# A selective scan: how sixteen states' inputs and products are shared among TensorE, GpSimd and VectorE

## What was changed

TensorE makes the inputs of 11 states instead of 8 and GpSimd of 5 (0, 3, 6, 9, 12) instead of 8. VectorE multiplies four states by C instead of six, GpSimd twelve instead of ten. A TensorE input, which was 8 matmuls of 128 by 128 on 128 columns, becomes 8 blocks of four quarters, 32 matmuls of 64 by 64 on 64 columns. A block is now every eighth position instead of 128 adjacent ones, so the matmul writes PSUM, and the transposes read SBUF, with a stride of 8 elements. The diagonals are 64 columns wide; they live in a ring of 14 (`NR`) and ScalarE builds them earlier, spread over the chunk ahead. There are four rate buffers for TensorE units instead of two (`ND`). GpSimd's wait for a free input buffer is written for the new order of states.

```diff
--- before.py
+++ after.py
@@ -502,9 +502,9 @@
     nc.all_engine_barrier()
 
 
-BY_TENSOR = tuple(range(1, NST, 2))
-BY_GPSIMD = tuple(range(0, NST, 2))
-VECTOR_STATES = (2, 3, 6, 10, 12, 14)
+BY_GPSIMD = tuple(range(0, NST, 3))[:5]
+BY_TENSOR = tuple(n for n in range(NST) if n not in BY_GPSIMD)
+VECTOR_STATES = (2, 6, 10, 14)
 POOL_STATES = tuple(n for n in range(NST) if n not in VECTOR_STATES)
 HALF = 64
 BLOCKS = CK // 128
@@ -519,8 +519,9 @@
         def sb(name, shape, dt=FP32):
             return ctx.enter_context(nc.sbuf_tensor("b_" + name, shape, dt))
 
-        NS, NI, ND, NH = 2, 3, 2, 7
+        NS, NI, ND, NH = 2, 3, 4, 7
         NT_S, NP_S = len(BY_TENSOR), len(BY_GPSIMD)
+        NR = NT_S + 3
         CHUNKS = SEQ * NC
         GROUPS = CHUNKS * EB
         UNITS = GROUPS * NST
@@ -528,7 +529,7 @@
 
 
 
-        TURN_X, TURN_B = 12, 6
+        TURN_X, TURN_B = 10, 6
         TURN_B_IN = EB - 2
         Y_AT = 4
 
@@ -538,7 +539,8 @@
         diag_d = sb("diag_d", [128, EB, 128])
         sel = sb("sel", [128, len(VECTOR_STATES), HALF], BF16)
         b_row = sb("b_row", [128, NP_S, CK])
-        diag_b = sb("diag_b", [128, NT_S, CK])
+        two_ident = sb("two_ident", [128, HALF])
+        diag_b = sb("diag_b", [128, NR, BLOCKS, HALF])
         dtx_t = sb("dtx_t", [128, 2, CK])
         b_t = sb("b_t", [128, BLOCKS, NST])
         inp = sb("inp", [128, NI, CK])
@@ -552,7 +554,7 @@
         p_y = ctx.enter_context(nc.psum_tensor("b_p_y", [128, 2, TT], FP32))
 
         s = {k: sem("b_" + k) for k in (
-            "a_exp", "a_neg", "made", "ident", "sel", "kept_zeroed", "kept_loaded", "diag_d", "xs", "c1",
+            "a_exp", "a_neg", "made", "ident", "two_ident", "sel", "kept_zeroed", "kept_loaded", "diag_d", "xs", "c1",
             "b_turn", "b_t", "diag_b", "x_turn", "dtx_t", "spread", "decay", "input_pool", "input_pe", "scan",
             "product_dve", "product_pool", "summed", "skip", "carried", "y_out", "sp_go")}
         b_loaded = [sem(f"b_row{n}") for n in BY_GPSIMD]
@@ -575,12 +577,14 @@
         vector_units = [u for u in range(UNITS) if not by_pool(u)]
         vector_turn = {u: i for i, u in enumerate(vector_units)}
         pool_turn = {u: i for i, u in enumerate(u for u in range(UNITS) if by_pool(u))}
-        tensor_turn = {u: i for i, u in enumerate(u for u in range(UNITS) if by_tensor(u))}
-        gpsimd_turn = {u: i for i, u in enumerate(u for u in range(UNITS) if not by_tensor(u))}
+        tensor_units = [u for u in range(UNITS) if by_tensor(u)]
+        gpsimd_units = [u for u in range(UNITS) if not by_tensor(u)]
+        tensor_turn = {u: i for i, u in enumerate(tensor_units)}
+        gpsimd_turn = {u: i for i, u in enumerate(gpsimd_units)}
 
         def build_step(c, k):
 
-            return 2 * k - 3 if c == 0 else (c * EB - 1) * NST + 3 + 13 * k // 5
+            return k + k // 3 - 3 if c == 0 else (c - 1) * CARRIES + 24 + 33 * k // 10
 
         builds = {build_step(c, k): (c, k) for c in range(CHUNKS) for k in range(NT_S)}
 
@@ -610,6 +614,12 @@
         def block_of(b):
 
             return slice(b * 128, (b + 1) * 128)
+
+        def steps_of(b, i=None):
+
+
+            first, last = (0, CK) if i is None else (i * TT, (i + 1) * TT)
+            return slice(first + b, last, BLOCKS)
 
         def part(dram, g):
 
@@ -700,7 +710,7 @@
                     pool.wait_ge(b_loaded[i], (chunk_of(u) + 1) * 16)
                 turn = gpsimd_turn[u]
                 if turn >= NI:
-                    pool.wait_ge(s["scan"], u - 2 * NI + 1)
+                    pool.wait_ge(s["scan"], gpsimd_units[turn - NI] + 1)
                 pool.tensor_tensor(inp[:, turn % NI, :], dtx[:, g % 2, :], b_row[:, i, :], ALU.mult
                                    ).then_inc(s["input_pool"], 1)
 
@@ -743,11 +753,13 @@
                 if k == 0 and part == 0:
                     act.wait_ge(s["b_t"], c + 1)
                     if c == 0:
-                        act.wait_ge(s["ident"], 1)
-                if c and part == 0:
-                    act.wait_ge(s["input_pe"], tensor_turn[(c * EB - 1) * NST + n] + 1)
+                        act.wait_ge(s["two_ident"], 2)
+                i = c * NT_S + k
+                if i >= NR and part == 0:
+                    old, k_old = (i - NR) // NT_S, (i - NR) % NT_S
+                    act.wait_ge(s["input_pe"], tensor_turn[(old * EB + EB - 1) * NST + BY_TENSOR[k_old]] + 1)
                 for b in range(part * BLOCKS // 2, (part + 1) * BLOCKS // 2):
-                    ins = act.activation(diag_b[:, k, block_of(b)], ident[:, :], ACT.Copy, scale=b_t[:, b, n:n + 1])
+                    ins = act.activation(diag_b[:, i % NR, b, :], two_ident[:, :], ACT.Copy, scale=b_t[:, b, n:n + 1])
                 ins.then_inc(s["diag_b"], 1)
 
             def make_decay(u):
@@ -755,7 +767,8 @@
                 if n == 0:
                     act.wait_ge(s[f"dt{g % 2}"], (g // 2 + 1) * 16)
                 if by_tensor(u):
-                    wait(act, "scan", u - 2 * ND + 1)
+                    if tensor_turn[u] >= ND:
+                        act.wait_ge(s["scan"], tensor_units[tensor_turn[u] - ND] + 1)
                     out = decay[:, tensor_turn[u] % ND, :]
                 else:
                     wait(act, "scan", u - NS + 1)
@@ -777,7 +790,7 @@
             turned_x(0)
             for u in range(-3, UNITS + Y_AT + 1):
                 g, n = u // NST, u % NST
-                for part_of in range(2):
+                for part_of in (1, 0):
                     if u - part_of in builds:
                         c, k = builds[u - part_of]
                         make_diagonals(c, k, part_of)
@@ -802,6 +815,8 @@
                 dve.tensor_copy(sel[:, i, :], pick_row[:, n:n + 1].broadcast_to([128, HALF])).then_inc(s["sel"], 1)
             dve.wait_ge(s["a_loaded"], 32)
             dve.wait_ge(s["ident"], 1)
+            for i in range(2):
+                dve.tensor_copy(two_ident[half(i), :], ident[half(i), half(i)]).then_inc(s["two_ident"], 1)
             for e in range(EB):
                 dve.tensor_scalar(diag_d[:, e, :], ident[:, :], dsk[:, e:e + 1], None, ALU.mult).then_inc(s["diag_d"], 1)
             for tile in kept.zeroed:
@@ -839,14 +854,14 @@
                 pe.wait_ge(s["b_rows"], (c + 1) * 16)
                 to = p_y[:, 0, :] if c == 0 else p_c
                 for b in range(BLOCKS):
-                    mm = pe.transpose(to[:, b * NST:(b + 1) * NST], b_rows[:, block_of(b)], ident[0:NST, 0:NST])
+                    mm = pe.transpose(to[:, b * NST:(b + 1) * NST], b_rows[:, steps_of(b)], ident[0:NST, 0:NST])
                 mm.then_inc(s["b_turn"], 1)
 
             def turn_x(g):
 
                 pe.wait_ge(s[f"dtx{g % 2}"], (g // 2 + 1) * 16)
                 for b in range(BLOCKS):
-                    mm = pe.transpose(p_c[:, block_of(b)], dtx[:, g % 2, block_of(b)], ident[:, :])
+                    mm = pe.transpose(p_c[:, block_of(b)], dtx[:, g % 2, steps_of(b)], ident[:, :])
                 mm.then_inc(s["x_turn"], 1)
 
             def make_input(u):
@@ -857,8 +872,10 @@
                     pe.wait_ge(s["diag_b"], built(chunk_of(u), k))
                 wait(pe, "scan", u - NS + 1)
                 for b in range(BLOCKS):
-                    mm = pe.matmul(p_op[:, u % NS, block_of(b)], dtx_t[:, g % 2, block_of(b)], diag_b[:, k, block_of(b)],
-                                   start=True, stop=True)
+                    for i, j, _ in quarters:
+                        mm = pe.matmul(p_op[half(j), u % NS, steps_of(b, i)],
+                                       dtx_t[half(i), g % 2, b * 128 + j * HALF:b * 128 + (j + 1) * HALF],
+                                       diag_b[half(i), (chunk_of(u) * NT_S + k) % NR, b, :], start=True, stop=True)
                 mm.then_inc(s["input_pe"], 1)
 
             def spread(u):
```

## What the kernel has to compute

```python
def step(h, inp):
    dt_t, B_t, C_t, x_t = inp
    h = jnp.exp(dt_t[:, :, None] * A) * h + (dt_t * x_t)[:, :, None] * B_t[:, None, :]
    y_t = jnp.einsum('ben,bn->be', h, C_t)
    return (h, y_t)
h0 = jnp.zeros((Bb, D_INNER, D_STATE), x.dtype)
xs = (dt.transpose(1, 0, 2), Bm.transpose(1, 0, 2), Cm.transpose(1, 0, 2), xr.transpose(1, 0, 2))
_, ys = jax.lax.scan(step, h0, xs)
y = ys.transpose(1, 0, 2) + xr * D
```

## Baseline

| | before |
|---|---|
| time, median of 3 runs | 2497.54 us |
| profiled execution, its own time | 2508.26 us |
| span of its slowest core (core 2) | 2506.4 us |
| PE / PEld busy | 2056.0 us (82%) / 1098.2 us (44%) |
| DVE busy | 1779.8 us (71%) |
| ACT busy | 1157.0 us (46%) |
| POOL busy | 1154.4 us (46%) |
| instructions | 31177, of them 11878 matmuls |

### Its profile

The page is one execution under the profiler, slowest core; times in us unless marked ns, Lnnn a source line. Parts: engine busy times, 40 slices in busy tenths (PEclk is TensorE's granted clock), DMA queues, the critical chain, the costliest instruction groups (busy, mean ns, idle before and its releaser), DMA issues. The chain is left out here.

```text
span 2506.4 us, 31177 instructions; the slowest of 8 cores (2477.7 to 2506.4 us)
## 1 busy us (share of the span) xinstructions
PE 2056.0 (82%) x11878; PEld 1098.2 (44%) x11878; DVE 1779.8 (71%) x1525; ACT 1157.0 (46%) x1874; POOL 1154.4 (46%) x572
## 2 busy tenths in 40 slices
PE   7986368788778888878775749849999999999998
PEld 3332134444444444545443214414333332567776
DVE  1898269999999999999997457761666662134443
ACT  3664356656575757574753020011144546044443
POOL 0242169999999999999996012222200000000000
PEclk9898679999999999999999867875899999589999
DMA  2367973627181617171712956610000000000000
GB/s 62 101 239 235 236 149 95 188 58 198 44 204 43 213 43 206 51 205 51 202 35 55 309 108 105 97 21 0 0 1 1 1 1 1 1 1 7 8 1 13
DMA packets 113763, 224.77 MB, mean 90 GB/s; under 512 B 43744, under 2 KB 48912, under 8 KB 113232
## 3 DMA queue, kind: packets, MB, share of 16 engines
q1 hardware_dynamic: 113616, 222.78, 33.8%
HBM read 151.73 MB, written 71.01 MB: 89 GB/s over the span
## 5 line engine op out<-in xcount | busy, mean ns | idle before, releaser
L714 POOL TENSOR_TENSOR b_hid<-b_hid,b_c_row 128x1024 f32<-128x1024 f32 x240 | 566.2, 2366 | 50.5 <-ACT b_carry L767 29.5
L860 PE MATMUL b_p_op<-b_diag_b,b_dtx_t 128*128 128x128 f32 x3072 | 396.9, 283 | 165.1 <-DVE b_hid L821 156.9
L860 PEld LDWEIGHTS b_p_op<-b_diag_b,b_dtx_t 128*128 128x128 f32 x3072 | 362.1, 194 | 329.3 <-DVE b_hid L821 184.4
L704 POOL TENSOR_TENSOR b_inp<-ahead_room,b_b_row 128x1024 f32<-128x1024 f32 x192 | 454.5, 2367 | 8.9 <-DMA b_b_row<-row_scratch 8.9
L899 PE MATMUL b_p_y<-b_hid,kept_ident 64*64 64x512 f32 x3072 | 373.2, 596 | 7.1 <-POOL b_hid L714 6.2
L821 DVE TENSOR_TENSOR_SCAN b_hid<-b_decay,b_carry,b_p_op 128x1024 f32<-128x1024 f32 x144 | 336.0, 2333 | 2.7 <-PE b_p_op L860 1.5
L821 DVE TENSOR_TENSOR_SCAN b_hid<-b_p_op,b_carry,b_inp 128x1024 f32<-128x1024 f32 x144 | 336.4, 2336 | 0.0
L767 ACT ACTIVATE b_carry<-b_hid 128x1 f32<-128x1 f32 x384 | 76.3, 199 | 336.1 <-DVE b_hid L821 332.4
L1615 DVE TENSOR_REDUCE g_part_max<-g_p_s 128x1 f32<-128x1024 f32 x128 | 155.4, 1221 | 98.2 <-PE g_p_s L1722 97.2
L763 ACT ACTIVATE b_decay<-ahead_room,ahead_a_neg 128x1024 f32<-128x1024 f32 x192 | 217.7, 1134 | 0.0
L763 ACT ACTIVATE b_p_op<-ahead_room,ahead_a_neg 128x1024 f32<-128x1024 f32 x192 | 211.6, 1102 | 0.1
(11 more groups left out here) (215 smaller groups left out, 2995.3 us busy)
## 6 DMA issues: line engine op xcount, KB each, us to landing
b_c_row<-row_scratch SPq DMA_DIRECT2D x80, 512.0 KB, 16.7
b_b_row<-row_scratch SPq DMA_DIRECT2D x64, 512.0 KB, 16.7
xs_scratch<-a_xs SPq DMA_DIRECT2D x16, 768.0 KB, 5.7
dt_scratch<-a_dt SPq DMA_DIRECT2D x16, 768.0 KB, 7.0
dtx_scratch<-a_dtx SPq DMA_DIRECT2D x16, 768.0 KB, 5.8
ahead_room<-dt_scratch SPq DMA_DIRECT2D x24, 512.0 KB, 3.6
ahead_room<-dtx_scratch SPq DMA_DIRECT2D x24, 512.0 KB, 3.6
ahead_room<-xs_scratch SPq DMA_DIRECT2D x24, 512.0 KB, 5.5
```

The lines of the kernel that those rows point to most:

```text
L704: pool.tensor_tensor(inp[:, turn % NI, :], dtx[:, g % 2, :], b_row[:, i, :], ALU.mult).then_inc(s["input_pool"], 1)
L714: pool.tensor_tensor(h, h, c_row[:, i, :], ALU.mult).then_inc(s["product_pool"], 1)
L860: mm = pe.matmul(p_op[:, u % NS, block_of(b)], dtx_t[:, g % 2, block_of(b)], diag_b[:, k, block_of(b)], start=True, stop=True)
```

## On the chip

Run time went up by 4.0%.

| | before | after |
|---|---|---|
| time, median | 2497.54 us | 2601.13 us |
| ratio (95% interval) | | 1.0401 (1.0377 to 1.0426) |
| span of the slowest core | 2506.4 us | 2599.3 us |
| scan stage, first to last scan on VectorE | 1055 us | 1163 us |
| VectorE idle in it | 29.6 us | 193.0 us |

The kernel is 4% slower.

The account below looks back on a forecast made before the run. The prediction took VectorE to bound the scan stage, with a floor of 42.2 us a group after the change. 2497.5 us before, less 57 for products, plus 10 for waits, gave 2450 us, range 2435 to 2600.

Parts of the forecast that it names:

- VectorE's gain: Scan stage: two products fewer on VectorE save 2.39 us in each of 24 groups, 57 us in all.
- The rate of the quarters: TensorE in the scan: an input of 64 matmuls of 64x64 takes 1.8 us, against 2.05 us before.
- the break-even: TensorE in the scan: at 2.3 us an input, the change would neither gain nor lose time.
- strongest way to slower: TensorE in the scan becomes the limit at 50.5 us a group; kernel about 2640 us; chance of slower 0.31.
- Its first arm: TensorE's inputs: load and matmul pairs come at 45 ns sustained, so an input costs 2.9 us.
- Its other arm: TensorE's inputs: its sequencer starves on four times as many input instructions, so an input costs 2.9 us.
- the term for waits: Scan stage: three inputs of four now follow one another directly, for which 10 us in all was allowed.
- the sum of work: Scan stage, per group: VectorE 42.2 us, GpSimd 40.2, TensorE 38.4; VectorE's saving is 57 us in all.

## Afterwards

### Why the prediction was wrong

The prediction was 2450 us with a range of 2435 to 2600, and faster with a chance of 0.64. The kernel took 2601.13 us.

**The main cause is a wait between two engines' program orders.** In a group's 16 steps, ScalarE's copy of the transposed dt x out of PSUM went from step 12 to step 10, while TensorE's wait for it follows the vector state ahead of state 10, and so moved to iteration 8 when states 3 and 12 were taken from VectorE. TensorE stood still until the scan of state 9 was over, and VectorE then waited about 5.4 us in each of 23 groups and 4.5 us at a like copy (that of B) in each of 7 chunks, 157 of its 188 us of waits for inputs of TensorE. Moving the two copies to TensorE's steps brought the changed kernel from 2601 to 2501 us. Making the copies equally late in the kernel before, with nothing else changed, made that kernel 125 us slower.

**VectorE's gain was right.** The forecast was 57 us from two products fewer in each group; VectorE's busy time in the scan fell from 1025.4 to 970.0 us, 55 us.

**The rate of the quarters was right in kind and mis-sized.** The prediction put an input made of quarters at 1.8 us, with the break-even at 2.3. An undisturbed input of 64 matmuls with 64 loads takes 1.16 us in the trace, and the next operation starts 0.98 us behind its start (the median of 182 in the changed kernel at full clock, 0.93 to 1.11). Two rows of the kernel with its copies moved:

```profile
776.11 1.16 PE L876 MATMUL b_p_op<-b_diag_b,b_dtx_t 64*64 64x64 f32 x64
777.09 1.04 PE L916 MATMUL b_p_y<-b_hid,kept_ident 64*64 64x512 f32 x8
```

Before, the same distance was 1.98 us (median) for 16 matmuls of 128x128. The quarters took half of it, which is what the prediction had given for the arithmetic alone; the weight loads did not set the rate. It had got their rate by dividing the length of a group of eight loads, 0.21 or 0.36 us, by eight. But such a length holds one whole load, 133 ns, at its end, and in the shorter group all eight started within 75 ns:

```profile
L899 PEld LDWEIGHTS b_p_y<-b_hid,kept_ident 64*64 64x64 f32 x3072 | 106.1, 133 | 136.5 <-issue 106.5
```

TensorEngine Tiling (Array Packing) in the Trainium skill, under "Key Properties", says that different tiles can load weights and multiply in parallel. This case's trace agrees: 64 pairs start within 0.98 us, 15 ns a pair, where one load lasts 133 ns. The prediction named as its strongest way to slower that pairs of load and matmul come at 45 ns, or that TensorE's sequencer starves, with about 2640 us. Its first arm, pairs at 45 ns and an input of 2.9 us, did not happen. The kernel came out slower all the same, so the rival had the right sign with a mechanism that was not the main one.

**Its other arm, a sequencer that starves, was real and second in size.** A sequencer that starves is TensorE standing idle for want of instructions. The prediction took it as a constant rate that makes TensorE the limit. In fact it comes in clusters, while the rows of the next chunk fill the DMA engines, because TensorE uses up a 16 KB block of instructions in 6.4 us instead of 17.7. With the two copies moved it still cost 55 us: when the loads of the rows of B and C wrote one partition instead of 128, that kernel went from 2501 to 2446 us, and TensorE's idle time without a wait in the scan from 64.9 to 7.7 us. The same cut left the kernel before at a ratio of 1.0016 (0.9966 to 1.0066). The quarters alone, with the old shares of the engines, cost 31 us. "Runtime: NRT & Kernel Launch" in the Trainium skill, under "Instruction fetch mechanics", says that instructions are refilled in blocks of 16 KiB and that the cost of crossing a block is mostly hidden. The packets here are of that size, but the cost is not hidden in this stage: with the copies moved, 21 waits of over 1 us, 58.7 us in sum, ended 1.3 to 1.6 us behind such a packet. The measurement decides.

**The step that failed is the term for waits.** It was 10 us "in all", on the ground that three inputs of four follow one another directly (of the 11 states that TensorE serves, six directly follow another). VectorE's idle time in the scan grew by 163 us instead (29.6 to 193.0). The diff showed `TURN_X` moved from 12 to 10 and the vector states thinned out; the prediction left out where TensorE's wait then lands and where ScalarE's copy stands. It said of ScalarE only that it had room, which it had (675.7 us busy of 1163); it was the order of its work that cost time. With the copies moved and the row loads cut the kernel took 2446 us, near the forecast 2450, and VectorE's waits in the scan were 37 us against 30 before, inside the 10 us allowed. That kernel leaves out part of the loads, so this is a sign and no proof that the sum of work was right, and that its order and the supply of instructions were what was missed.

**What the lower clock cost is open.** The granted clock of the scan fell from 0.98 to 0.90 with the change and to 0.93 with the late copies alone, and was 0.94 with the copies moved. It makes each stall longer (1.57 us for the input behind it instead of 1.16). But it was 0.89, as low as after the whole change, with the quarters alone and the old shares, where VectorE stood still for only 27 us more than before; so it does not come from the late copies only. No run here prices it. It also is not tried whether loading the rows in smaller pieces, or through other queues, would give the changed kernel its 55 us without leaving work out.

### What to carry to other kernels

When a change moves work among engines that run fixed program orders, list for every cross-engine step the iteration in which each side reaches it, before and after: here a producer two steps behind its consumer cost 100 us, more than the 55 us of work that the change took from VectorE. Four times as many instructions for the same arithmetic were cheap on the engine here and dear in supply; look for the stretches in which bulk transfers fill the DMA engines. And a wait that the trace puts down to "issue" in the middle of a run of matmuls is to be held against the instruction packets.

### What the runs showed of the hardware

The quarters ran faster than I had thought: 64 matmul instructions (fp32) of 64x64 on 64 columns with their weight loads in 0.98 us from start to start, 15 ns a pair, where 16 of 128x128 on 128 columns took 1.98 us, 124 ns a pair. And TensorE can run dry of instructions: 5.16 us at a stretch with the DMA engines 95% busy, in the middle of an addition, at a place where the program has no wait. The block of instructions that ended this wait took 0.92 us to arrive but began 13.6 us behind the one before, where 6.4 is the median.
